# A selective-state mixer: which PSUM banks the chunk's front products, state product and output projection use

### Which function is being tuned?

```python
def mixer(u, in_proj_w, conv_w, conv_b, dt_bias, A_log, D, rms_w, out_w):
    # u: (2, 2048, 128); 2 heads of 128, state of 64
    z, x, B, C, dt = split(einsum('bld,ed->ble', u, in_proj_w))
    dt = softplus(dt + dt_bias)
    x, B, C = split(silu(depthwise_conv4([x, B, C]) + conv_b))
    def step(state, inp):                    # over the 2048 tokens
        decay = exp(dt_t * -exp(A_log))
        state = decay * state + B_t[:, :, None, :] * x_t[..., None]
        return state, einsum('bhpn,bhn->bhp', state, C_t)
    y = scan(step) + D * x
    y = y * rsqrt(mean(y * y) + RMS_EPS) * rms_w * sigmoid(z)
    return einsum('bld,ed->ble', y, out_w)

x = x + layernorm(mixer(layernorm(x)))       # then experts, recurrence, attention
```

### What does the change do?

FR becomes two banks, PB[2] and PB[7], taken by the parity of the chunk. OP moves from PB[7] into columns 128 and up of PB[4], whose first 128 columns hold SP. TensorE's `front(k + 2)` then waits only for VectorE's front of chunk k. The state product waits until ScalarE has copied out the output projection of the step before, and `project_out` of step k waits until VectorE's state update of step k is done; so does the last set of sums after the loop.

```diff
-        IN, XP, FR, SP, OP = [PB[0], PB[3]], PB[1], PB[2], PB[4], PB[7]
+        IN, XP, FR, SP, OP = [PB[0], PB[3]], PB[1], [PB[2], PB[7]], PB[4], PB[4][:, P:4 * P]
...
-                gp = FR[:, q * FW:(q + 1) * FW]
+                gp = FR[q][:, 0:FW]
...
@@ TensorE, front(k)
                 if k == 0:
                     pe.wait_ge(s_dce, 2)
-                else:
-                    pe.wait_ge(s_Bw, k)
+                elif k >= 2:
+                    pe.wait_ge(s_Bw, k - 1)
...
@@ TensorE, back(k)
                 if k >= 1:
                     pe.wait_ge(s_upd, k + 1)
+                if k >= GT + 1:
+                    pe.wait_ge(s_oev, k - GT)
                 for h in range(HEADS):
                     pe.matmul(SP[h * NS:(h + 1) * NS, 0:P], BW[q][:, h, :], XT[q][:, h * P:(h + 1) * P], start=True, stop=True)
...
@@ TensorE, project_out(g, c), k = 4g + c
                 if k >= 1:
                     pe.wait_ge(s_oev, k)
+                pe.wait_ge(s_upd, k + GT + 2)
...
@@ TensorE, after the loop
             pe.wait_ge(s_oev, TILES - GT)
+            pe.wait_ge(s_upd, TILES + 1)
```

More of the change, by code:

```diff
@@ L1585, in _ @@
             act.wait_ge(s_dct, 1)
-            act.activation(decT[:, 1:P], FR[0:2 * TILES, 1:P], ACT.Copy).then_inc(s_dce, 1)
-            act.activation(decT[:, P:WIN], FR[0:2 * TILES, P:WIN], ACT.Copy).then_inc(s_dce, 1)
+            act.activation(decT[:, 1:P], FR[0][0:2 * TILES, 1:P], ACT.Copy).then_inc(s_dce, 1)
+            act.activation(decT[:, P:WIN], FR[0][0:2 * TILES, P:WIN], ACT.Copy).then_inc(s_dce, 1)
             evict_in(0, 1)
@@ L1878, in front @@
                 pe.wait_ge(s_c0, 32 * (g + 1))
-                pe.matmul(FR[:, q * FW + NS:(q + 1) * FW], xc[g % 2][2][0:NS, tok], C0[g % 2][0:NS, tok],
+                pe.matmul(FR[q][:, NS:FW], xc[g % 2][2][0:NS, tok], C0[g % 2][0:NS, tok],
                           start=True, stop=True)
-                pe.transpose(FR[:, q * FW:q * FW + NS], xc[g % 2][2][0:NS, tok], ident[0:NS, 0:NS]).then_inc(s_g, 1)
+                pe.transpose(FR[q][:, 0:NS], xc[g % 2][2][0:NS, tok], ident[0:NS, 0:NS]).then_inc(s_g, 1)
             def back(k):
@@ L1918, in _ @@
             pe.wait_ge(s_decay, 1)
-            pe.transpose(FR[0:2 * TILES, 0:P], decay[:, 0:2 * TILES], ident[:, :])
-            pe.transpose(FR[0:2 * TILES, P:2 * P], decay[:, 2:2 * TILES + 2], ident[:, :]).then_inc(s_dct, 1)
+            pe.transpose(FR[0][0:2 * TILES, 0:P], decay[:, 0:2 * TILES], ident[:, :])
+            pe.transpose(FR[0][0:2 * TILES, P:2 * P], decay[:, 2:2 * TILES + 2], ident[:, :]).then_inc(s_dct, 1)
             project_in(0, 1)
```

### What does the profiler show before the change?

One profiled execution on the slowest core, in us unless ns is written; L12 is line 12 of the kernel. 1 busy time (PEld: TensorE's weight loads), 2 busy tenths in 40 slices (PEclk: granted clock), 3 DMA queues, 4 the chain that ended last, 5 costly groups with the idle time before them and its releaser, 6 DMA issues.

```text
span 785.5 us, 13747 instructions
## 1 busy us (share of the span) xinstructions
PE 487.5 (62%) x3100; PEld 398.1 (51%) x3101; DVE 484.9 (62%) x1532; ACT 363.6 (46%) x911; POOL 252.2 (32%) x280
## 2 busy tenths in 40 slices
PE   1756999996798350799999988888720004200082
PEld 1633565664575350799999978877510002100062
DVE  4038966886837557344444456567595985688561
ACT  4543565668751430455555544549650028421032
POOL 2001222323211777777100177600487700000000
PEclk9996888996777555799999999999955557555565
DMA  9721211221100921333222244411111300111000
GB/s 285 301 59 30 67 43 41 55 55 35 44 11 5 349 73 51 112 114 118 78 62 67 72 110 108 110 55 39 41 34 51 104 4 0 53 55 54 4 1 4
DMA packets 65721, 57.96 MB, mean 74 GB/s; under 512 B 8452, under 2 KB 52580, under 8 KB 65668
## 3 DMA queue, kind: packets, MB, share of 16 engines
q1 hardware_dynamic: 43876, 37.54, 16.4%
q0 software_dynamic: 6240, 12.73, 5.4%
q10 hardware_dynamic: 15552, 7.08, 3.1%
HBM read 30.46 MB, written 24.74 MB: 70 GB/s over the span
## 4 chain that ended last, share of the span: by engine, by line
PE 39%; DVE 17%; issue 14%; POOL 14%; ACT 9%; DMA 3%; ACTq 1%; DVEq 1%; SPq 0%; POOLq 0%
PE PB L1997 10%; PE PB L1984 10%; POOL F L656 7%; POOL slots_x L645 6%; PE PB L1859 4%; ACT A L1489 4%; DVE st L703 3%; PE PB L1914 2%; PE PB L1830 2%; PE PB L1912 2%; PE PB L1879 2%; DVE F L840 2%; PE PB L1875 1%; PE PB L1891 1%; DVE A L1208 1%
## 5 line engine op out<-in xcount | busy, mean ns | idle before, releaser
L1681 ACT ACTIVATE HB<-PB,bup 128x128 f32<-128x128 f32 x432 | 123.0, 370 | 96.6 <-PE PB L1984 54.0
L656 POOL DMA_INDIRECT F<-slots_y,posu x96 | 100.2, 1044 | 150.4 <-DMA slots_y<-YT 121.7
L1984 PE MATMUL PB<-XGT,WUB 128*128 128x128 f32 x864 | 117.7, 280 | 15.6 <-DVE WUB L1173 15.3
L1997 PE MATMUL PB<-F,HB 128*128 x864 | 119.3, 281 | 0.9 <-ACT HB L1681 0.6
L1984 PEld LDWEIGHTS PB<-XGT,WUB 128*128 128x128 f32 x864 | 106.1, 194 | 20.1 <-DVE WUB L1173 18.7
L645 POOL DMA_INDIRECT slots_x<-A,posu x96 | 95.5, 995 | 35.9 <-issue 28.7
L1997 PEld LDWEIGHTS PB<-F,HB 128*128 128x128 f32 x864 | 104.8, 192 | 4.2 <-issue 2.9
L1173 DVE COPY WUB<-F 128x512 f32 x108 | 47.0, 435 | 59.9 <-PE PB L1984 33.3
L1821 PE MATMUL PB<-ident,A 128*128 128x128 f32 x80 | 18.0, 383 | 95.2 <-ACT A L1489 95.2
L1821 PEld LDWEIGHTS PB<-ident,A 128*128 128x128 f32 x80 | 13.3, 198 | 99.7 <-ACT A L1489 67.7
L840 DVE SCALAR_TENSOR_TENSOR F<-F,WM 128x512 f32<-128x512 f32 x72 | 62.2, 866 | 1.7
(11 more groups left out here) (342 smaller groups left out, 973.6 us busy)
## 6 DMA issues: line engine op xcount, KB each, us to landing
slots_x<-zt SPq DMA_DIRECT2D x3, 2304.0 KB, 17.5
XG<-slots_x SPq DMA_DIRECT2D x108, 64.0 KB
slots_y<-YT ACTq DMA_DIRECT2D x108, 64.0 KB
F<-dec_rows SPq DMA_DIRECT2D x16, 258.0 KB, 3.1
F<-wup SPq DMA_DIRECT2D x4, 768.0 KB, 10.5
F<-wdown SPq DMA_DIRECT2D x4, 768.0 KB, 12.0
F<-dec_rows SPq DMA_DIRECT2D x32, 64.5 KB, 3.3
X<-u SPq DMA_DIRECT2D x8, 256.0 KB, 5.5
```

The costliest lines, as they stand in the source:

```text
L656: pool.indirect_dma_start(RG[:, (t * TOPK + k) * D:(t * TOPK + k + 1) * D], None, slots_y[0:made * P, :], bass.IndirectOffsetOnAxis(posu[: ...
L1681: m = act.activation(HB[i % 3][:, c * P:(c + 1) * P], PB[2 + i % 3][:, c * P:(c + 1) * P], ACT.Gelu, bias=bup[:, bass.ds(e * HC + c, 1)])
L1984: m = pe.matmul(PB[2 + i % 3][:, c * P:(c + 1) * P], WUB[i % 2][:, c * P:(c + 1) * P], XGT[i % 2][:, :], start=True, stop=True)
L1997: m = pe.matmul(b, HB[i % 3][:, c * P:(c + 1) * P], WD[:, bass.ds(e * HID + c * D, D)], start=(c == 0), stop=(c == HC - 1))
```

### How fast was the old version?

| | before |
|---|---|
| median of 3 runs | 786.01 us |
| the profiled execution | 787.25 us |
| its span in the trace | 785.5 us |
| TensorE matmul busy | 487.5 us (62%) |
| VectorE busy | 484.9 us (62%) |
| ScalarE busy | 363.6 us (46%) |
| GpSimd busy | 252.2 us (32%) |
| granted TensorE clock, mean | 0.781 |

### What was predicted before the run?

The prediction took TensorE as the engine most nearly full in the chunk loop, passing work back and forth with VectorE. A 7.2 us loss less 1 to 2 us gave 5 to 6 us, so 791.5 us, 80% between 787.0 and 796.0 us.

### What happened to the run time?

New time over old: 1.0278, so slower.

The changed kernel takes 804.82 us (median of 4 executions, 801.21 to 811.38), the kernel before 786.0 us (median of 4): 1.0278 times as long, with a 95% interval of 1.0176 to 1.038. By the medians that is 18.8 us slower, or 1.024 times; the ratio goes by the means, and one of the four executions of the kernel before took 776.57 us. I had forecast 791.5 us with 796.0 us as the upper bound, so the direction was right and the size far too small. The profiled execution, at 801.21 us the shortest of the four, spans 799.4 us, 13.9 us more than the span before.

What follows compares the result with a forecast made beforehand.

Steps and rivals of the forecast that it cites:

- The wait as the cost, and where it sits: At c = 0 the output projection waits for VectorE's state update, held back by convolutions, making TensorE about 1.2 us later.
- c = 1 would not be paid again: The next step has a similar gap, but TensorE is already late by as much, so no second cost.
- About 1.2 us a group: State product, and all TensorE work behind it, starts about 1.2 us later at c = 0, at 140.0 against 138.86 us.
- The sum: Over the chunk loop, 6 x 1.2 = 7.2 us lost, less 1 to 2 us gained, gives 5 to 6 us.
- Groups 1 to 6 as the only ones that pay: Only these six groups have both a projection and convolutions at c = 0, so they lose 7.2 us together.
- 1 to 2 us back from the freed front: TensorE's front no longer waits for VectorE to read the front products of the chunk before, gaining 1 to 2 us.
- The strongest way to the other side: VectorE sets the pace in norm-statistics groups, absorbing delays; freed front removes 3 of its 5.0 us: 784.5 us; faster 0.12.
- The delay passes on to the experts' scatters: The expert stage's scatters start from the mixer's end, so the loop's 5 to 6 us loss passes on.

### Why the prediction had the direction right and the size wrong

**Main cause.** The kernel became 18.8 us slower because TensorE's output projection now waits for VectorE's state update, which comes late where VectorE does convolutions or routing work first, and because TensorE's clock then falls to its lower level for the work behind the wait. That wait, added alone to the kernel before, gives 805.16 us against 804.82 us for the whole change. With the update moved ahead of the convolutions the changed kernel takes 788.67 us. With the added wait alone kept in the kernel before, and matrix products that nobody reads put ahead of it at the first of each group's four chunks (c = 0), the time is 795.12 us, so some 10 of about 19 us go when TensorE has work there. The other 9 us cannot be called the price of a longer path. The filled kernel ran groups 1 to 4 at a granted clock of 1.00, above the 0.88 of the kernel before. Its last scatter of the expert stage started at 377.31 us, against 376.24 us before and 391.17 us with the wait alone. Up to there the filling took back 13.9 of 14.9 us; most of what is left came later, in code that is the same in all three kernels.

**The wait as the cost, and where it sits: right.** The forecast said that at c = 0 the projection would come behind an update that convolutions hold back. In the changed kernel's trace the update at c = 0 of group 3 starts at 142.09 us and the projection's first product at 142.57 us, after 1.23 us of idle TensorE. The forecast also said that c = 1 would not be paid again. TensorE does not wait there in groups 1 to 4; in group 3 the projection of c = 1 starts at 147.22 us, behind an update that started at 146.36 us. In group 5 it did wait there, for 1.58 us, after 2.39 us at c = 0.

**About 1.2 us a group: near right as the length of the wait.** The trace of the changed kernel has 1.28, 1.23 and 1.05 us in groups 2, 3 and 4. Groups 1 and 6 have none: TensorE was at its lower clock there and came to the projection only when the update was done. With the wait filled and the clock at 1.00, a group took 81.10 / 4 = 20.3 us. The kernel before at clock 1.00 took (18.47 + 18.83) / 2 = 18.65 us. The difference is 1.6 us, and the filling, which ran 0.8 us past the update in group 3, is part of it.

**The sum took the clock as given: the step that failed.** The forecast added delays, 7.2 us for six groups, and held everything else at its old length; a loss through the clock was put at nothing. But groups 3 and 4 ran at full clock (1.00 granted, 2.4 GHz) in the kernel before, and the changed kernel's clock there was 0.92 and 0.79; from 143.0 to 146.4 us and from 163.9 to 174.1 us, behind the idle gaps of the added wait, the granted clock was 0.52 and 0.51, which is the lower level (1.2 GHz). Over groups 1 to 4 the mean fell from 0.88 to 0.79, and the four groups went from 83.21 to 95.47 us. What follows is an estimate from these windows. At the lower level half of the clock is missing, so time at that level is twice the missing share of the stretch: 2 x 0.12 x 83.21 = 20.0 us before and 2 x 0.21 x 95.47 = 40.1 us after. Before, taking 18.65 us as each group's length at full clock, its price was (83.21 - 4 x 18.65) / 20.0 = 0.43 us for each microsecond at the lower level. The added 20.1 us cost about 8.6 us by this rate, which leaves 12.3 - 8.6 = 3.7 us, 0.9 us a group, for the wait itself; the three waits in the trace of these groups sum to 3.6 us. The clock term, which the forecast did not have, is more than twice that, and nearly twice the 4 x 1.2 = 4.8 us that it had for these groups.

What decides whether the clock falls is not shown. In the kernel before, TensorE stood idle for 0.78 and 0.49 us in group 2 and for the same 0.78 and 0.49 us in group 3, but the granted clock was 0.78 in the one and 1.00 in the other. What the runs show is that with the added wait both of groups 3 and 4 have a low stretch, and that with the wait filled none of groups 1 to 4 has one.

The Trainium skill, TensorE: Matmul & The Clock Gate, section "HAM oscillation — how this bites in real kernels", describes a matmul loop in which the wait for a DMA drops the clock and the products behind the wait start at the lower level; its waits are of about 3 to 5 us. The trace agrees on the order with shorter gaps: behind an idle gap of 1.23 us the four Y products (L1891) took 1.06 us instead of 0.61 us.

**Groups 1 to 6 as the only ones that pay: wrong.** The forecast counted convolutions alone. The loop before does not end at about 230 us either, as I had read it; its last group runs from 232 to 254 us. In that group VectorE does part of the expert routing ahead of the update, and from 240 us on the changed kernel has three waits for it there with 6.0 us, TensorE's longest, 4.1 us, among them (3.5 us of it would otherwise be spent on the front, see below). Groups 5 to 7 together were 4.7 us longer.

**1 to 2 us back from the freed front: wrong.** The changed kernel with the front's old wait took 805.91 us against 804.82 us, no difference beyond the spread. The old wait costs 3.5 us in one place, in the last group, and 0.85 us follow ahead of the projection; without it TensorE waits 4.07 us ahead of the projection instead, for the same update. The kernel before had such a wait in the last group too, of 2.56 us, which the forecast missed because it read the waits only up to 225 us:

```profile
238.70 0.69 PE L1875 MATMUL PB<-ident,F 128*128 128x128 f32 x2 [2.56 <-DVE F L861]
```

With the update early in both, old and new banks took 789.2 and 788.67 us. The removed wait was not what the loop's pace hung on: the added one took its place.

**The state product's wait for ScalarE's copy: rightly left out.** Alone it gave 786.02 us, the time of the kernel before.

**The strongest way to the other side: did not come.** It had VectorE take the delays up. In groups 1 to 4 VectorE waited longer for TensorE instead: ahead of the update (L873) 13.3 us before and 25.1 us after. The 784.5 us given for this way also do not follow from its terms, since 3 us off 786.0 us would be 783.0 us.

**The delay passes on to the experts' scatters: right in the main.** The first scatter started at 252.79 us before and at 267.41 us after, 14.6 us later, and the span grew by 13.9 us. The last group's first Y operation on VectorE (L881) started 17.0 us later, at 271.06 against 254.04 us. In both kernels the first scatter started ahead of it, so 2.4 of the 3 us that come back were back at that scatter.

What stays open: how the loss in groups 5 to 7 divides between clock and waits. The projection's wait was not taken away within the shared bank, for TensorE would then write into a bank that VectorE reads. The Trainium skill, PSUM — Partial Sum Buffer, section "Terms", calls two engines on one bank and quadrant at once a collision error; no run here shows it, since every kernel kept the two apart.

### What carries over to other kernels?

When two results move into one PSUM bank, the price is the wait that each writer gains on the other's reader, so look where that reader stands in its engine's order before choosing the pair; here moving the reader (the state update) ahead of convolutions took away nearly all of an 18.8 us loss. Where TensorE is nearly full and its granted clock changes between stretches, as here, price an added idle gap with what the products take at the lower clock behind it, and not by its own length alone. A removed wait counts only if no later wait takes its place: 3.5 us of waiting ahead of the front became waiting ahead of the projection here, and no time was won.

### What did the runs show of the hardware that was not expected?

Work that nobody reads made a kernel faster: with eight more matrix instructions in each filled gap the time went from 805.16 to 795.12 us, and the granted clock of groups 1 to 4 from 0.79 to 1.00. The kernel before, which has no idle gap at this place, was itself at 0.88 there, so the filling lifted the clock above that of the kernel before: 81.10 us for the four groups against 83.21 us, with more work and a longer path. Filling the kernel before itself was not tried.

The mean clock over the span does not order the executions by itself. The changed kernel's slowest, 811.38 us, had a mean granted clock of 0.763 and its fastest, 801.21 us, one of 0.769, but 804.17 and 805.46 us had 0.771 and 0.772.
